# A fifth residual buffer in a depthwise-convolution and squeeze-excite kernel, made from shorter boxes, tables that share zeros, and two high parts

## What was changed

- A box keeps 112 of its 128 columns (`KEPT`), in the scratch memory, in its loads and in SBUF. The box load reads rows of 448 bytes instead of 512.
- A table is 192 wide instead of 256: neighbouring tables share their zeros.
- `hi` has two parts instead of three, so the cast of patch p waits until the convolution of pair p-2 is done, instead of p-3.
- The room gives a fifth residual buffer in `xres`. Before the second image four tiles are loaded instead of three. The load of tile u+3 in step u now waits for the store of tile u-2 instead of u-1.
- `boxes`, `xT`, `hi`, `whi` and `wlo` lie in one piece, which gives four late residual tiles and the second `z`. The order of the late buffers is new, and so are the waits of the loads of tiles 19 to 23.
- VectorE does both adds of a tile and the first transpose of the next ahead of the second cast of a step.

```diff
-    TAB = ROWS * 2 * COLS
+    CUT = 2 * ROWS
+    KEPT = BOX - CUT
+    TAB = BOX + BOX // 2
+    TABN = 4 * TAB + BOX // 2
-    HS = 3
+    HS = 2
+    MAIN = 5
-    saved = nc.dram_tensor("boxes_scratch", (PAIRS // 4, P, 8 * BOX), f32).ap()
+    saved = nc.dram_tensor("boxes_scratch", (PAIRS // 4, P, 8 * KEPT), f32).ap()
...
-        late = sb("late", [P, XTN + HN])
...
-        late2 = sb("late2", [P, BS * 2 * BOX + 8 * TAB])
...
-        xres = sb("xres", [P, 4, Z])
+        BN, XTN, HN = BS * 2 * KEPT, -(-XS * XN // 8) * 8, -(-HS * XN // 8) * 8
+        late = sb("late", [P, BN + XTN + HN + 2 * TABN])
...
+        xres = sb("xres", [P, MAIN, Z])
...
-        RES = ([xres[:, k] for k in range(4)] + [late[:, Z * k:Z * k + Z] for k in (0, 1, 3)]
-               + [late2[:, Z * k:Z * k + Z] for k in range(2)])
+        RES = [xres[:, k] for k in range(MAIN)] + [late[:, Z * k:Z * k + Z] for k in range(4)]
+        ZLATE = 4 * Z
...
-            late_order = (0, 1, 4, 7, 5, 6, 2, 8, 3)
-            b_ = u_ % 4 if u_ < TAIL else late_order[(u_ - TAIL) % NR]
+            late_order = (1, 2, 3, 6, 5, 4, 7, 8, 0)
+            b_ = u_ % MAIN if u_ < TAIL else late_order[(u_ - TAIL) % NR]
...
-            return bass.AP(tab, p % 2 * 2 * TAB + BOX // 2, [[4 * TAB, P], [TAB, 2], [1, BOX]])
+            return bass.AP(tab, p % 2 * 2 * TAB + BOX // 2 + CUT, [[TABN, P], [TAB, 2], [1, KEPT]])
...
-                    src = bass.AP(slides.tensor, (rb * C + HC * h + c) * ROWS * SLIDE, [[SLIDE, 2 * ROWS], [ROWS, PW], [1, BOX]])
-                    sp.dma_start(boxes[:, p % BS, BOX * rb:BOX * rb + BOX], src).then_inc(box_loaded[p % BS], 16)
+                    src = bass.AP(slides.tensor, (rb * C + HC * h + c) * ROWS * SLIDE + CUT,
+                                  [[SLIDE, 2 * ROWS], [ROWS, PW], [1, KEPT]])
+                    sp.dma_start(boxes[:, p % BS, KEPT * rb:KEPT * rb + KEPT], src).then_inc(box_loaded[p % BS], 16)
...
-                if t == N * STEPS - 1:
-
-                    sp.wait_ge(conv_done, 2 * NP - 6)
-                if u >= 0:
+                if u >= 1:
                     load_res(u + 3)
-                if t in (STEPS // 4, STEPS // 2, 3 * STEPS // 4):
-                    load_res(t * 4 // STEPS - 1)
+                if t in (3, 6, 9, 12):
+                    load_res(t // 3 - 1)
...
+            sp.wait_ge(conv_done, 2 * NP - 4)
+            load_res(TAIL + 3)
             sp.wait_ge(wlo_done, NP)
-            load_res(TAIL + 3)
+            load_res(TAIL + 4)
+            load_res(TAIL + 5)
             sp.wait_ge(conv_done, 2 * NP - 2)
-            load_res(TAIL + 4)
+            load_res(TAIL + 6)
             sp.wait_ge(conv_done, 2 * NP)
-            for u in range(TAIL + 5, TAIL + 8):
-                load_res(u)
+            load_res(TAIL + 7)
             for u in range(TAIL, N * STEPS):
                 load_res(u + 8)
...
                 if u >= 0 and t != N * STEPS - 2:
                     add(u, 0)
-                if 2 * t + 3 < NP:
-                    x_hi(2 * t + 3)
-                if u >= 0 and t != N * STEPS - 2:
                     add(u, 1)
                 if (t + 1) % STEPS and u >= 0:
                     z_in(u + 1, 0)
+                if 2 * t + 3 < NP:
+                    x_hi(2 * t + 3)
+                if (t + 1) % STEPS and u >= 0:
                     z_in(u + 1, 1)
```

More of the change, by code:

```diff
@@ L61, in conv_se_kernel @@
         room = -(-nc.sbuf_base // 32) * 32
-        XTN, HN = -(-XS * XN // 8) * 8, -(-HS * XN // 8) * 8
-        late = sb("late", [P, XTN + HN])
[L64 to L68, removed]
-        late2 = sb("late2", [P, BS * 2 * BOX + 8 * TAB])
-        boxes = nc.alloc_sbuf_tensor_at("boxes", [P, BS, 2 * BOX], f32, offset=room2)
-        whi = nc.alloc_sbuf_tensor_at("whi", [P, 2, 2 * TAB], f32r, offset=room2 + 4 * BS * 2 * BOX)
-        wlo = nc.alloc_sbuf_tensor_at("wlo", [P, 2, 2 * TAB], f32r, offset=room2 + 4 * BS * 2 * BOX + 16 * TAB)
-        xres = sb("xres", [P, 4, Z])
+        BN, XTN, HN = BS * 2 * KEPT, -(-XS * XN // 8) * 8, -(-HS * XN // 8) * 8
+        late = sb("late", [P, BN + XTN + HN + 2 * TABN])
+        boxes = nc.alloc_sbuf_tensor_at("boxes", [P, BS, 2 * KEPT], f32, offset=room)
+        xT = nc.alloc_sbuf_tensor_at("xT", [P, XS * XN], f32, offset=room + 4 * BN)
+        lo = nc.alloc_sbuf_tensor_at("lo", [P, XS, XN], f32r, offset=room + 4 * BN)
+        hi = nc.alloc_sbuf_tensor_at("hi", [P, HS, XN], f32r, offset=room + 4 * (BN + XTN))
+        whi = nc.alloc_sbuf_tensor_at("whi", [P, TABN], f32r, offset=room + 4 * (BN + XTN + HN))
+        wlo = nc.alloc_sbuf_tensor_at("wlo", [P, TABN], f32r, offset=room + 4 * (BN + XTN + HN + TABN))
+        xres = sb("xres", [P, MAIN, Z])
         zT = sb("zT", [P, Z])
@@ L85, in conv_se_kernel @@
         fc2r = sb("fc2r", [P, 2, R + 1])
-        prod = sb("prod", [P, R, C])
+        prod = zT[:, Z - R * C:Z].rearrange("p (r c) -> p r c", r=R)
         rest = sb("rest", [P, R, 3])
@@ L103, in conv_se_kernel @@
         first_raw = [bass.AP(zT, 6 * BOX * p, [[Z, P], [1, 6 * BOX]]) for p in range(FIRST)]
-        stage = bass.AP(xres, 0, [[4 * Z, C], [1, WIN * SLIDE]])
+        stage = bass.AP(xres, 0, [[MAIN * Z, C], [1, WIN * SLIDE]])
         assert params.shape[1] == 49 + 25 + 9 + 3 + C + 1 + R + 1
@@ L166, in conv_se_kernel @@
         res_loaded = [sem("res_loaded%d" % b) for b in range(NR)]
-        out_pooled = [sem("out_pooled%d" % b) for b in range(4)]
+        out_early = [sem("out_early%d" % b) for b in range(MAIN)]
         out_stored = [sem("out_stored%d" % b) for b in range(NR)]
@@ L192, in lo_of @@
             return (lo_pool, by_pool) if p in pool_pairs else (lo_vec, p + 1 - by_pool)
-        RES = ([xres[:, k] for k in range(4)] + [late[:, Z * k:Z * k + Z] for k in (0, 1, 3)]
-               + [late2[:, Z * k:Z * k + Z] for k in range(2)])
-        assert BS * 2 * BOX == Z and 8 * TAB == Z
+        RES = [xres[:, k] for k in range(MAIN)] + [late[:, Z * k:Z * k + Z] for k in range(4)]
+        ZLATE = 4 * Z
+        assert ZLATE + Z <= BN + XTN + HN + 2 * TABN
         TAIL = LAST * STEPS
-        assert TAIL % 4 == 0
-        res_buf, loads, pooled, stores = [], [0] * NR, [0] * NR, [0] * NR
+        assert TAIL % MAIN == 1
+        res_buf, loads, early, stores = [], [0] * NR, [0] * NR, [0] * NR
         for u_ in range(N * STEPS):
-            late_order = (0, 1, 4, 7, 5, 6, 2, 8, 3)
-            b_ = u_ % 4 if u_ < TAIL else late_order[(u_ - TAIL) % NR]
+            late_order = (1, 2, 3, 6, 5, 4, 7, 8, 0)
+            b_ = u_ % MAIN if u_ < TAIL else late_order[(u_ - TAIL) % NR]
             loads[b_] += 1
-            res_buf.append((b_, loads[b_], stores[b_] or pooled[b_], stores[b_] == 0))
+            res_buf.append((b_, loads[b_], stores[b_] or early[b_], stores[b_] == 0))
             if u_ < TAIL:
-                pooled[b_] += 1
+                early[b_] += 1
             else:
@@ L218, in z_part @@
             if second(u):
-                return late[:, 2 * Z + Z // 2 * h:2 * Z + Z // 2 * h + Z // 2]
+                return late[:, ZLATE + Z // 2 * h:ZLATE + Z // 2 * h + Z // 2]
             return zT[:, Z // 2 * h:Z // 2 * h + Z // 2]
@@ L243, in box_of @@
         def box_of(p):
-            return bass.AP(boxes, p % BS * 2 * BOX, [[BS * 2 * BOX, P], [BOX, 2], [1, BOX]])
+            return bass.AP(boxes, p % BS * 2 * KEPT, [[BS * 2 * KEPT, P], [KEPT, 2], [1, KEPT]])
         def inner(tab, p):
-            return bass.AP(tab, p % 2 * 2 * TAB + BOX // 2, [[4 * TAB, P], [TAB, 2], [1, BOX]])
+            return bass.AP(tab, p % 2 * 2 * TAB + BOX // 2 + CUT, [[TABN, P], [TAB, 2], [1, KEPT]])
         def store_out(eng, u):
@@ L253, in store_out @@
             eng.wait_ge(out_done, 2 * u + 2)
-            eng.dma_start(out[u // STEPS, u % STEPS], RES[b]).then_inc((out_pooled if u < TAIL else out_stored)[b], 16)
+            eng.dma_start(out[u // STEPS, u % STEPS], RES[b]).then_inc((out_early if u < TAIL else out_stored)[b], 16)
         block_ = ctx.enter_context(nc.Block())
@@ L309, in load_res @@
                 if count:
-                    sp.wait_ge((out_pooled if by_pool else out_stored)[b], 16 * count)
+                    sp.wait_ge((out_early if by_pool else out_stored)[b], 16 * count)
                 sp.dma_start(RES[b], resid[u // STEPS, u % STEPS]).then_inc(res_loaded[b], 16)
@@ L362, in _ @@
                 sp.wait_ge(out_stored[b], 16 * stores[b])
-                if pooled[b]:
-                    sp.wait_ge(out_pooled[b], 16 * pooled[b])
+                if early[b]:
+                    sp.wait_ge(out_early[b], 16 * early[b])
         @block_.gpsimd
@@ L369, in _ @@
             nc.gpsimd.memset(stage, 0.0).then_inc(stage_zeroed, 1)
-            nc.gpsimd.memset(whi[:, :, :].bitcast(f32).rearrange("p a e -> p (a e)"), 0.0).then_inc(tabs_zeroed, 1)
+            nc.gpsimd.memset(whi[:, :].bitcast(f32), 0.0).then_inc(tabs_zeroed, 1)
             pool.wait_ge(params_loaded, 16)
```

(9 more changed lines are left out.)

## The computation

```python
# x: (16, 64, 256, 256) float32
def _dwconv(x, w, b, pad):          # one filter for each channel
    y = conv_general_dilated(x, w, (1, 1), [(pad, pad), (pad, pad)],
                             feature_group_count=x.shape[1])
    return y + b[None, :, None, None]
xm = _dwconv(x, w7, b7, 3) + _dwconv(x, w5, b5, 2) + _dwconv(x, w3, b3, 1)
y = mean(xm, axis=(2, 3))
y = relu(y @ fc1_w.T + fc1_b)
y = sigmoid(y @ fc2_w.T + fc2_b)
x_se = xm * y[:, :, None, None]
out = einsum('nchw,oc->nohw', x_se, w1x1) + b1x1[None, :, None, None]
return out + x
```

## Where the time went without the edit

| | |
|---|---|
| time, median of 3 runs | 432.22 us (431.93 to 432.23) |
| the profiled execution | 433.11 us |
| its span, slowest core | 431.3 us (all cores 427.9 to 431.3) |
| mean granted TensorE clock | 0.942 |
| PE, DVE, ACT, POOL busy | 396.6, 274.5, 120.9, 102.6 us |
| transfers | 30088 packets, 117.35 MB, mean 272 GB/s |
| chain that ended last | PE 81%, DMA 9%, DVE 4% |

### Profiler output for the unedited kernel

One profiled execution on the slowest core, in us unless ns is written; L12 is line 12 of the kernel. 1 busy time (PEld: TensorE's weight loads), 2 busy tenths in 40 slices (PEclk: granted clock), 3 DMA queues, 4 the chain that ended last, 5 costly groups with the idle time before them and its releaser, 6 DMA issues.

```text
span 431.3 us, 8095 instructions; the slowest of 8 cores (427.9 to 431.3 us)
## 1 busy us (share of the span) xinstructions
PE 396.6 (92%) x3366; PEld 275.0 (64%) x3366; DVE 274.5 (64%) x272; ACT 120.9 (28%) x328; POOL 102.6 (24%) x104
## 2 busy tenths in 40 slices
PE   9999999999999999999999999999999988889700
PEld 4889999999999985666666666666576322122100
DVE  4454554544354447966658878775746799999920
ACT  2334334344353453233333333332233100000000
POOL 8122211312112131743333322233242000000000
PEclk9999999999999999999999999999999967886865
DMA  7886786796877649889999999999989999999997
GB/s 186 213 240 159 227 272 199 249 297 157 240 193 244 203 143 308 291 249 304 266 325 256 310 304 305 318 314 315 310 293 289 313 341 317 321 323 331 321 380 255
DMA packets 30088, 117.35 MB, mean 272 GB/s; under 512 B 3364, under 2 KB 11236, under 8 KB 21860
## 3 DMA queue, kind: packets, MB, share of 16 engines
q1 hardware_dynamic: 25076, 82.55, 66.3%
q10 hardware_dynamic: 4976, 34.29, 20.9%
HBM read 78.32 MB, written 38.50 MB: 271 GB/s over the span
## 4 chain that ended last, share of the span: by engine, by line
PE 81%; DMA 9%; DVE 4%; issue 1%; DVEq 1%; POOL 0%; POOLq 0%
PE ps_conv L658 68%; PE ps_mix L679 10%; DMA out_tiles<-xres 5%; DMA xres<-in_residual 4%; PE ps_mix L692 3%; DVE late L511 1%; DVE zT L511 1%; DVE late L519 1%; DVE xres L519 1%; DVEq L50 1%; PE ps_conv L679 1%; PE ps_mix L687 0%; PE ps_mix L626 0%; PE ps_mix L631 0%; PE ps_mix L629 0%
## 5 line engine op out<-in xcount | busy, mean ns | idle before, releaser
L443 ACT ACTIVATE Y<-ps_conv,cbias 128x512 f32<-128x512 f32 x128 | 91.6, 731 | 189.1 <-PE ps_conv L658 176.5
L496 DVE CAST hi<-xT 128x1089 fp32r<-128x1089 f32 x63 | 54.0, 857 | 93.5 <-DMA xT<-in_blocks 55.1
L658 PE MATMUL ps_conv<-hi,whi 64*128 64x512 f32 (+1 forms) x768 | 110.7, 416 | 0.6 <-issue 0.6
L402 POOL TENSOR_TENSOR wlo<-boxes,whi 128x256 fp32r<-128x256 f32 x64 | 56.2, 878 | 224.8 <-ACT whi L432 224.7
L658 PE MATMUL ps_conv<-lo,whi 64*128 64x512 f32 (+1 forms) x768 | 108.8, 411 | 0.0
L658 PE MATMUL ps_conv<-hi,wlo 64*128 64x512 f32 (+1 forms) x768 | 108.5, 410 | 0.0
L658 PEld LDWEIGHTS ps_conv<-hi,whi 64*128 64x128 f32 (+1 forms) x768 | 79.6, 187 | 28.1 <-ACT Y L443 12.2
L658 PEld LDWEIGHTS ps_conv<-lo,whi 64*128 64x128 f32 (+1 forms) x768 | 81.5, 187 | 15.2
L658 PEld LDWEIGHTS ps_conv<-hi,wlo 64*128 64x128 f32 (+1 forms) x768 | 81.6, 188 | 14.8
L679 PE MATMUL ps_mix<-zT,w 32*64 32x512 f32 x768 | 62.5, 669 | 5.9 <-DVE zT L511 5.9
L519 DVE SCALAR_TENSOR_TENSOR xres<-ps_mix,ob,xres 128x1024 f32<-128x1024 f32 x40 | 50.5, 1274 | 27.1 <-PE ps_mix L679 27.1
(11 more groups left out here) (52 smaller groups left out, 50.7 us busy)
## 6 DMA issues: line engine op xcount, KB each, us to landing
xT<-in_blocks SPq DMA_DIRECT2D x63, 544.5 KB, 7.1
xres<-in_residual SPq DMA_DIRECT2D x23, 1024.0 KB, 13.2
out_tiles<-xres ACTq DMA_DIRECT2D x23, 1024.0 KB, 11.3
late<-in_residual SPq DMA_DIRECT2D x9, 1024.0 KB, 17.6
out_tiles<-late ACTq DMA_DIRECT2D x9, 1024.0 KB, 21.0
boxes_scratch<-boxes SPq DMA_DIRECT2D x8, 512.0 KB, 8.3
boxes<-boxes_scratch SPq DMA_DIRECT2D x8, 512.0 KB, 13.7
boxes<-slides_scratch SPq DMA_DIRECT2D x60, 64.0 KB, 5.0
```

The lines of the kernel that those rows point to most:

```text
L402: nc.gpsimd.tensor_tensor(inner(wlo, p), box_of(p), inner(whi, p).bitcast(f32), ALU.subtract).then_inc(wlo_done, 1)
L443: nc.scalar.activation(kept(n, c + a, h), ps_conv[:, (2 * p + a) % 4].rearrange("p (j m k) -> p m k j", j=JB, k=2), ACT.Identity, bias=cbi ...
L496: nc.vector.tensor_copy(hi[:, p % HS], patch(p)).then_inc(hi_done, 1)
L658: last = mm(ps_conv[:, (2 * p + a) % 4], taps, window, start=(k == 0 and rb == 0 and s == 0), stop=(k == 2 and rb == 1 and s == 2))
```

## On the chip

New time over old: 0.9979, so close to no change.

| | before | changed |
|---|---|---|
| median | 432.26 us (20 runs) | 431.4 us (20 runs) |
| ratio to before | 1 | 0.9979, 95% interval 0.9971 to 0.9988 |
| the profiled execution | 433.11 us | 431.58 us |
| its span, slowest core | 431.3 us | 429.8 us |
| bytes moved | 117.35 MB | 115.81 MB |

On another chip the same pair gave a ratio of 0.9977 (0.9960 to 0.9995). The change gains 0.9 us, a third of the forecast.

What follows compares the result with a forecast made beforehand. TensorE sets the pace to about 337 us, then about 95 us of transfers at 322 GB/s end the kernel. One tile of lead, 2.9 of 3.3 us, other terms 0: 432.2 - 2.9 gives 429.3 us, range 426.0 to 432.6.

Steps and rivals of the forecast that it cites:

- one tile of lead: Before the convolution ends: the fifth buffer moves one more tile, 1.05 MB or 3.3 us at 322 GB/s, taken as 2.9 us.
- the fourth early tile: Early loads: it moves from a nearly full stretch into one at a share of 0.75, only adding room.
- three loads that were to leave 10 us earlier: Loads of tiles 16, 17 and 18: with five buffers they wait for an older store and leave some 10 us earlier.
- the bytes of the boxes: Reloaded boxes, 280 to 330 us: an eighth cut, 0.5 MB, frees 1.7 us at 304 GB/s as room for the tile.
- the late cast: Patch casts with two high parts: each waits one pair later, still over 4 us before its use; 0.
- The strongest way to the other side: Narrower box rows and later casts delay TensorE about 0.1 us a pair, extra tile finds no gap: 436 us; slower: 0.15.
- The new order of the late buffers: In the tail after the convolution: the order of buffers changes and no byte does; 0.

## Review

### Why the prediction was right in direction and wrong in size

The kernel went from 432.3 to 431.4 us, inside the stated range (426.0 to 432.6) and faster, as forecast. The forecast gain was 2.9 us, the measured one 0.9 us.

**The main cause of the measured outcome.** Three terms make it up, and in the runs they add. The fifth buffer keeps the transfer queues fed in the last 35 us of the convolution: with its use undone the ratio to the kernel before was 0.9998 instead of 0.9978, so it brings 0.9 us. The shorter reloads bring at most 1.3 us: with their bytes put back by copies the ratio was 1.0008. The rest of the change costs at most 1.1 us: with both undone the ratio was 1.0026, above the kernel before. If the copies cost more than the bytes did, these last two shrink together. Each of the three is uncertain by 0.5 to 0.7 us. In that rest is the first image's gate, which waits behind a later cast: with the gate's first part moved ahead of it the ratio was 0.9959, 0.8 us better than the changed kernel.

**The step that failed: "one tile of lead".** The forecast took the fifth buffer for one more tile moved before the convolution ends, 1.05 MB or 3.3 us at 322 GB/s, less a little. The changed kernel gets no such lead. It still asks for tile u+3 in step u; the fifth buffer only lets that load wait for an older store. Tile 3 was asked for at 160.3 us before, and there it fitted: the share from 160 to 180 us was 0.90 with it. It went to 123.8 us, the share from 160 to 180 us fell to 0.67, and no load took the free place: tile 4 was asked for at 174.3 us before and at 172.0 us now. So of the 1.5 MB that the changed kernel was ahead at 160 us, 0.5 MB were left at 180 us, about what the shorter reloads still save behind it. The forecast had the fourth early tile leave a nearly full stretch for the one from 120 to 180 us at a share of 0.75; it left that very stretch, and the full one begins only after 180 us. Of the three loads that were to leave 10 us earlier, tile 16 left 5.4 us earlier, since it stands in SyncE's program behind a patch load that goes at 306.2 us; tile 17 left 10 us earlier; and tile 18 left 0.7 us later, since its new buffer waits for the store of tile 13 where its old one waited for a convolution. What the buffer gave by 335 us was 0.3 MB and not 1.05: 30.4 MB were left to move (mean of the cores), and 30.7 MB with its use undone; a single trace is good to about 0.2 MB here, so it is the ratios that carry the 0.9 us.

**A real tile of lead would not have paid 3.3 us either.** With every load moved one step ahead the kernel was 1 MB ahead at 320 us, and 0.9 us faster than the changed one. The queues then ran at shares of 0.87 and 0.88 from 300 to 335 us, because tile 18 waits for a store and leaves at 321.8 us and tile 19 waits for a convolution and leaves at 324.2 us. At 335 us the lead was down to 0.3 MB: in this kernel it is capped by the buffers that are free when the convolution ends. With the load of one tile in the middle cut to 3%, 1.02 MB gave 1.1 us, not 3.2, and there too 0.3 MB of lead was left at 335 us.

**Right: the bytes of the boxes, but in the wrong place of the sum.** The forecast counted 0.5 MB less in the reloads as room for the extra tile, 1.7 us, and not as a gain. Put back by copies, these bytes cost 1.3 us. In stretches at shares of 0.92 to 0.98 that is three quarters of their transfer time.

**Wrong by omission: the late cast.** The forecast gave the two high parts 0, as a cast has over 4 us before its use. That holds for the cast: the convolution's idle time ahead of its matmuls stayed at 0.0 us. It does not hold for what stands behind the cast in VectorE's program. The gate's first product began at 155.7 us instead of 151.7 us; its last small product then met GpSimd's subtraction and took 1.95 us instead of 0.17; and TensorE stood still for 0.40 us ahead of the gate's sum, in every core. Pair 34's result came 21.9 us after pair 30's instead of 21.4. At the end of the convolution 0.2 us of this was left (334.9 against 334.7 us, mean of the cores), as the kernel before lost time later on (1.0 us between pairs 36 and 63 in its slowest core), and the changed one did not. The Trainium skill, page "SBUF — State Buffer", section "SBUF: two separate sides", says that VectorE and GpSimd share a port pair that one instruction holds to its end, and that a VectorE operation with two inputs in SBUF is among those that can be blocked. The trace agrees: the small product ended at 159.63 us, GpSimd's subtraction at 159.60 us, and with the product ahead of the subtraction it took 0.17 us. In all eight cores it ended 0.02 or 0.03 us after the subtraction.

**Right: the narrow rows cost nothing.** The strongest way to the other side was that box rows of 448 bytes instead of 512 would hold TensorE up. Packets under 512 bytes rose from 3364 to 11044, and pair 30's result came at 150.4 us, before at 150.5 us (mean of the cores). Read from the packets of all eight cores, the 7680 box rows of a core took 33 to 40 ns each at 512 bytes, and 30 to 33 ns at 448 bytes (means). The Trainium skill, page "DMA: Bandwidth & Descriptors", section "Specifications", names 512 bytes as the least for full rate; from 512 to 448 bytes, in loads into SBUF, these rows show no step.

**What stays open.** The copies that stood in for the old bytes also write to memory, so 1.3 us is the most that the shorter reloads bring. Whole boxes beside the fifth buffer weren't tried, since both don't fit. Of the 1.1 us of the rest, 0.8 us (with an uncertainty of about 0.7) is the gate; the remainder is not told apart from nothing. The new order of the late buffers was not tried alone: from 335 us on 329 GB/s were moved against 331 before, too close to tell. At 335 us the changed kernel had 0.7 MB less left than the kernel before (30.4 against 31.1), which at 322 GB/s is 2.2 us, and the mean span of the cores fell by 1.8 us in these two profiled executions. The medians of 20 lie only 0.9 us apart. The same kernel traced on another chip had 30.6 MB left, so part of this is the spread of single executions; the rest isn't explained.

### What to carry to other kernels

A new buffer gives lead only if the loads are asked for in an earlier step. Ask, for each load, what it waits for in the new program, and whether the place it leaves is taken by another load; a lead that no buffer can hold at the end of the stretch is given back there.

When an instruction is made to wait longer, what stands behind it on its engine is moved too, even where the instruction itself has slack. Look for the one place in the program where something short and urgent, such as a gate, stands in that queue.

Two undo runs, and one with both undone, tell whether parts add up; here they showed a third term that neither alone would have shown. Where an undo stands in for the old work by other work, as the copies did here, its cost is a bound.

### What the runs showed of the hardware

VectorE's product of 128x8 elements took 0.17 us alone and 1.95 us beside a GpSimd subtraction of two SBUF inputs that had begun 0.2 us earlier; it ended 0.03 us after it. All eight cores of the changed kernel showed this within 0.01 us.

One megabyte left out of a stretch at a share of 0.96 shortened the kernel by 1.1 us, a third of its transfer time at 320 GB/s; 0.5 MB of copies added across it cost 1.3 us, three quarters of the 1.7 us that they take at 304 GB/s (the copies also write to memory). So in this kernel a stretch near full had no one price, though each of the two figures is uncertain by about 0.7 us.
